# Weight indices laid out as 32 rows on four partitions each, decoded with 96 moving columns, marked one piece a unit

## The chip, the cores and the metric

One core of a Trainium2 chip. The time is that of the device in microseconds, as a median of runs. Five engines work side by side: TensorE (PE), VectorE (DVE), ScalarE (ACT), GpSimd (POOL) and SyncE (SP), which here only issues DMAs.

## The reference, cut to what matters

The input x has 1024 tokens (8 tiles of 128) of 256 channels, the context 1024 keys. What is computed:

```
x = x + tanh(g_xattn) * attention(layernorm(x), ctx)   # 16 heads of 16
      q, k, v quantised to 127 levels per head or column,
      softmax, probabilities quantised to 255 levels
x = x + tanh(g_ffn) * ffn(layernorm(x))
      w = lut[idx]                       # 16 entries; gate, up: 688 x 256, down: 256 x 688
      h = silu(x @ gate.T) * (x @ up.T)
      x_out = h @ down.T
```

The weights of the FFN exist only as integers 0 to 15 and a table of 16 floats. The kernel has to turn them into float weights itself.

## The kernel before, in words

The attention is a loop over 128 units: unit u is head u % 16 of token tile u // 16. For each unit PE computes scores of 128 queries by 1024 keys into a score buffer S (two PSUM banks), VectorE takes their extreme (max_unit), ScalarE the exponential with its sum (exp_unit), SyncE transposes the probabilities of two units with one DMA, and six units later PE multiplies them with v (times_v). There are two score buffers up to unit TRIPLE and three from there on; the third, S[2], is where weights are decoded before. Buffers of probabilities are three pairs up to about TRIPLE and six after it; the last three lie in the room of the spread indices. Each engine's program is written out by hand: after its step of unit u it calls beside(u), which holds all other work due in that unit. From tile 2 on the FFN of tile t - 2 runs there (gate_up, down), and needs gate and up weights at unit 34 and down weights at unit 46.

Decoding goes like this. The indices of a matrix are loaded as integers, cast to 16 bits, kept in DRAM (keep_indices) and read back by broadcasting DMAs (spread_indices, in chunks CHUNKS, at units SPREADS), so that each of 16 index rows lies on 8 partitions, each partition standing for two of the 16 table entries (VP = 2). VectorE compares the spread indices with the entry numbers (mark_places): one instruction per entry gives ones and zeros in 16 bits. PE takes 128 columns of these marks as stationary weights and moves the pickers over them: for each index row the table entry split in three 16-bit parts, so 3 x 16 = 48 columns. ScalarE copies the result from PSUM (store_parts), GpSimd adds the three parts (add_parts). The work is cut in 30 pieces; a piece is 20 matmuls for gate and up (12 for the last of a matrix) and 16 for down. PIECE_AT gives the unit in which VectorE marks a piece, three pieces in four units, 1 to 39; PE decodes it one unit later and ScalarE and GpSimd handle it two units later. TRIPLE is 44.

Because eight partitions of one row could not be laid next to each other, SPREAD_PARTS cuts each spread in three DMAs. At the start, before any data has landed, PE runs WARM = 36 dummy matmuls (keep_warm), then the key projections (project_k), whose results VectorE quantises.

Of the kernel before, what the change touches and what calls it, by code (L numbers as in the profile page):

```python
# [6 lines left out]
def gated_cross_attention_and_lut_ffn(  # L7
# [17 lines left out]
    fp32, fp16, bf16 = mybir.dt.float32, mybir.dt.float16, mybir.dt.bfloat16  # L25
# [21 lines left out]
    IR = 16  # L47
# [21 lines left out]
    PARTS = PG * CC * IR  # L69
    HOTS = 2  # L70
    NPAIR = 3
    TRIPLE = max(PIECE_AT) // 2 * 2 + 6
# [3 lines left out]
    WARM = 36  # L76
# [3 lines left out]
    with ExitStack() as ctx:  # L80
        def sb(name, shape, dt):
            return ctx.enter_context(nc.sbuf_tensor(name, shape, dt))
# [19 lines left out]
        spread = [sb(f"spread{i}", [P, IC], bf16) for i in range(2)]  # L102
# [30 lines left out]
        marks = sb("marks", [P, HOTS, VP, PG * C], bf16)  # L133
        hot = [[marks[:, i, v, :] for v in range(VP)] for i in range(HOTS)]
        parts = [sb(f"parts{i}", [P, 3, PARTS], fp32) for i in range(2)]
        same_part = sb("same_part", [P, 2 * IR], fp32)
# [41 lines left out]
        hT_last = spread[0][:, IC - 2 * FCH * P:IC].bitcast(fp32)  # L178
# [133 lines left out]
        def decode_bank(i):  # L312
# [3 lines left out]

        SPREAD_PARTS = ((slice(0, IR), slice(0, VG // 2), P // 4),
                        (slice(0, IR // 2), slice(VG // 2, VG), 0),
                        (slice(IR // 2, IR), slice(VG // 2, VG), 3 * P // 4))
# [15 lines left out]
        def _(sp):  # L335
# [4 lines left out]
            for rows, groups, first in SPREAD_PARTS:  # L340
                sp.dma_start(entry[first:first + 4 * (rows.stop - rows.start), :], lut[groups, :].unsqueeze(0).broadcast_to(
                    [rows.stop - rows.start, VG // 2, VP])).then_inc(s["in_entry"], 16)
# [43 lines left out]
            def spread_indices(m, c):  # L386
                sp.wait_ge(kept[m], 16)
                if m >= 2:
                    sp.wait_ge(s["hot_ready"], len([q for q in PIECES if q[0] <= m - 2]))
                cols = slice(CHUNKS[m][c], CHUNKS[m][c + 1])  # L390
                for rows, groups, first in SPREAD_PARTS:
# [41 lines left out]
        def _(pool):  # L433
# [68 lines left out]
            def add_parts(i):  # L502
                m, at, n, rows = PIECES[i]
                pool.wait_ge(s["parts_stored"], i + 1)
                if i == 0:
                    pool.wait_ge(s["cleared"], 3)
                p = parts[i % 2]
                if m < 2:
                    target = (wg, wu)[m][:, :, at * IR:(at + n) * IR]
                    part = lambda e: p[:, e, 0:CC * n * IR].rearrange("p (k o) -> p k o", k=CC)  # L510
# [34 lines left out]
            def beside(u):  # L545
                t, h = divmod(u, H)
                if u - 2 in PIECE_AT:
                    add_parts(PIECE_AT[u - 2])
# [46 lines left out]
        def _(act):  # L595
# [59 lines left out]
            def exp_unit(u):  # L655
                t, h = divmod(u, H)
                act.wait_ge(s["bias_ready"], u + 1)
                p, j = divmod(u, 2)
                if pair_turn(p) and j == 0:
                    act.wait_ge(probsT_landed[pair_buffer(p)], 16 * pair_turn(p))  # L660
                if u == TRIPLE:
                    act.wait_ge(s["hot_ready"], NP)
                if t >= 2 and h == 0:
                    act.wait_ge(s["o_step"], t - 1)
                nc.scalar.activation(probs[pair_buffer(p)][:, j, :], score_buffer(u)[:, :], ACT.Exp, bias=ebias[u % 3][:, :], scale=-1.0,  # L665
                                     accum_out=psum_of_exp[t % 2][:, h:h + 1]).then_inc(s["probs_ready"], 1)

            def store_parts(i):
                m, at, n, rows = PIECES[i]
# [3 lines left out]
                cols = (CC if m < 2 else 1) * n * IR  # L673
# [37 lines left out]
            def beside(u):  # L711
                t, h = divmod(u, H)
                if u - 2 in PIECE_AT:
                    store_parts(PIECE_AT[u - 2])
# [31 lines left out]
        def _(dve):  # L746
# [26 lines left out]
            def make_pickers():  # L773
                dve.wait_ge(s["consts"], 5)
                dve.wait_ge(s["in_entry"], 16 * (len(SPREAD_PARTS) + 1))
                nc.vector.tensor_copy(identh[:, :], ident[:, :]).then_inc(s["identh_ready"], 1)
                nc.vector.tensor_reduce(same_part[:, :], ident[:, :].rearrange("p (r v) -> p r v", v=VG // 2), AX.X, ALU.add).then_inc(s["entry_step"], 1)
# [5 lines left out]
                both = same_part[:, :].rearrange("p (h q c) -> p h q c", h=2, q=2)  # L783
                chain(nc.vector.tensor_tensor(same_row[:, :].rearrange("p (h c) -> p h c", h=2), both[:, :, 0, :], both[:, :, 1, :],
                                              ALU.add), "entry_step", 7)
# [47 lines left out]
            def mark_places(i):  # L833
                m, at, n, rows = PIECES[i]
                end = (at + n) * C if m < 2 else (at[1] + n) * F
                for c, first in enumerate(CHUNKS[m][:-1]):
                    if first < end:
                        dve.wait_ge(in_spread[m][c], 16 * len(SPREAD_PARTS))
                if i >= HOTS:
                    dve.wait_ge(s["weights_ready"], i - HOTS + 1)  # L840
                indices = spread[m % 2]
                for v in range(VP):
                    target = hot[i % HOTS][v]
                    if m < 2:
                        target, source = target[:, 0:n * C], indices[:, at * C:(at + n) * C]
                    else:
                        f, j = at
                        target = target[:, 0:n * rows].rearrange("p (j f) -> p j f", j=n)
                        source = indices[:, :].rearrange("p (j f) -> p j f", f=F)[:, j:j + n, f * P:f * P + rows]
                    last = nc.vector.tensor_scalar(target, source, group_sb[:, v:v + 1], None, ALU.is_equal)  # L850
                last.then_inc(s["hot_ready"], 1)
# [79 lines left out]
            def beside(u):  # L931
# [14 lines left out]
                if u in PIECE_AT:  # L946
                    mark_places(PIECE_AT[u])
# [43 lines left out]
        def _(pe):  # L991
# [172 lines left out]
            def decode_weights(i):  # L1164
                m, at, n, rows = PIECES[i]
                pe.wait_ge(s["hot_ready"], i + 1)
# [5 lines left out]
                if m < 2:  # L1172
                    chunks = [((g * C + k * P), (k * n + g)) for g in range(n) for k in range(CC)]
                else:
                    chunks = [(j * rows, j) for j in range(n)]
                for first, to in chunks:
                    target = decode_bank(i)[0:rows, 0:3 * PARTS].rearrange("p (e c) -> p e c", e=3)[:, :, to * IR:(to + 1) * IR]
                    for v in range(VP):
                        last = nc.tensor.matmul(target, hot[i % HOTS][v][:, first:first + rows], pickers[:, v, :, :],  # L1179
                                                start=(v == 0), stop=(v == VP - 1))  # L1180
                last.then_inc(s["weights_ready"], 1)

            def beside(u):
# [27 lines left out]
                if u - 1 in PIECE_AT:  # L1211
                    decode_weights(PIECE_AT[u - 1])
# [117 lines left out]
```

## Time and profile before

| | us |
|---|---|
| median of 3 runs | 299.43 (296.51 to 300.27) |
| the profiled execution | 295.92 |
| its span, first to last instruction | 294.2 |
| VectorE busy | 242.9 (83%) |
| PE busy | 240.5 (82%) |
| ScalarE busy | 206.5 (70%) |
| GpSimd busy | 153.4 (52%) |

The span is what the trace covers; 1.7 us lie around it. Busy shares are means over stages that are bound differently, so the rows below are cut by stage. In rows of PE the duration of a group runs from its first matmul's start to its last one's end, where the last one's latency is counted.

### The profile page before, as it was taken

The numbers are of one execution on the slowest core, as the hardware profiler recorded it, in microseconds if no ns is written. First come the engines' busy times: TensorE is split into PE (matmuls) and PEld (weight loads), VectorE is DVE, ScalarE is ACT, GpSimd is POOL, SyncE is SP. The second block draws the span as 40 slices with busy tenths as digits, with TensorE's granted clock in tenths as the row PEclk, the third lists the DMA queues.
The fourth block names the chain that finished last, engine by engine and source line by source line (L and its number), as shares of the span: only waits on it lengthen the run. The fifth ranks groups of instructions, "written<-read, shape, count | busy, mean of one in ns | idle before, by whom it ended". The sixth has DMA issues, their size and how long they took to land. (4 is left out here: it accounts for less than half of the span.)

```text
span 294.2 us, 7160 instructions
## 1 busy us (share of the span) xinstructions
PE 240.5 (82%) x2646; PEld 167.3 (57%) x2646; DVE 242.9 (83%) x507; ACT 206.5 (70%) x388; POOL 153.4 (52%) x287
## 2 busy tenths in 40 slices
PE   5999416666876658797999999989999989979996
PEld 5665104344544335565666756756756755758975
DVE  3369898899398987999799899989989989996513
ACT  0423409876675666668979989988997997996333
POOL 1337555575247433786757457538528544344330
PEclk9999955775555758689999999999999999999999
DMA  7549999899999999989979999999999999987001
GB/s 246 170 174 194 182 314 256 220 237 187 225 224 188 226 232 225 188 169 192 146 162 203 209 235 176 182 255 194 243 187 181 209 201 217 221 180 145 18 2 37
DMA packets 164630, 56.27 MB, mean 191 GB/s; under 512 B 159474, under 2 KB 162676, under 8 KB 163956
## 3 DMA queue, kind: packets, MB, share of 16 engines
q1 hardware_dynamic: 162016, 53.71, 92.9%
q10 hardware_dynamic: 2580, 2.10, 2.3%
q8 instruction: 21, 0.34, 0.5%
q14 instruction: 13, 0.11, 0.1%
HBM read 13.85 MB, written 2.11 MB: 54 GB/s over the span
## 5 line engine op out<-in xcount | busy, mean ns | idle before, releaser
L859 DVE TENSOR_SCALAR_CACHE_REDUCE ctxT_sb<-S 128x1024 f16<-128x1024 f32 x128 | 152.6, 1218 | 17.9 <-PE S L1068 17.2
L665 ACT ACTIVATE work<-S,ebias 128x1024 uint16<-128x1024 f32 x86 | 95.5, 1113 | 29.5 <-DVE ctxT_sb L859 17.2
L1068 PE MATMUL S<-keysT,qT 64*128 64x512 f16 x256 | 55.4, 432 | 30.4 <-ACT work L665 20.7
L665 ACT ACTIVATE spread<-S,ebias 128x1024 uint16<-128x1024 f32 x42 | 46.5, 1110 | 4.0 <-DVE ctxT_sb L859 3.9
L1068 PEld LDWEIGHTS S<-keysT,qT 64*128 64x128 f16 x256 | 12.4, 94 | 50.8 <-ACT work L665 26.9
L850 DVE TENSOR_SCALAR marks<-spread,group_sb 128x1280 bf16<-128x1280 bf16 (+3 forms) x60 | 34.5, 615 | 0.8 <-PE S L1179 0.8
L539 POOL TENSOR_TENSOR vT<-vT 128x256 f32<-128x256 f32 x21 | 15.3, 727 | 37.7 <-ACT vT L700 37.7
L515 POOL TENSOR_TENSOR parts<-parts 128x160 f32<-128x160 f32 (+3 forms) x30 | 16.2, 540 | 34.2 <-ACT parts L674 34.2
L1138 PE MATMUL B<-yT,wg 128*128 128x128 f32 x144 | 25.2, 297 | 1.2 <-ACT vT L700 0.6
L1179 PE MATMUL S<-pickers,marks 128*128 128x48 bf16 (+1 forms) x536 | 23.5, 203 | 0.1
L1179 PEld LDWEIGHTS S<-pickers,marks 128*128 128x128 bf16 (+1 forms) x536 | 21.1, 110 | 3.1 <-issue 1.8
L1138 PEld LDWEIGHTS B<-yT,wg 128*128 128x128 f32 x144 | 18.9, 190 | 6.0 <-ACT yT L687 2.4
L1138 PE MATMUL B<-yT,wu 128*128 128x128 f32 x144 | 22.0, 275 | 0.0
L1138 PEld LDWEIGHTS B<-yT,wu 128*128 128x128 f32 x144 | 19.0, 192 | 0.0
L1150 PE MATMUL B<-wd,vT 128*128 128x256 f32 x72 | 18.4, 392 | 0.0
L526 POOL TENSOR_SCALAR nt<-rs,half 128x1 f32<-128x1 f32 x21 | 7.6, 360 | 19.7 <-DVE rs L896 18.3
L665 ACT ACTIVATION_READ_ACCUMULATOR work<-S,ebias 128x1 f32 x86 | 17.0, 198 | 0.0
L1100 PEld LDWEIGHTS A<-vint,spread 128*128 128x128 f16 x336 | 11.6, 96 | 8.3 <-issue 6.2
L543 POOL TENSOR_TENSOR vT<-vT 128x256 f32<-128x256 f32 x21 | 15.3, 731 | 1.8
L1100 PEld LDWEIGHTS A<-vint,work 128*128 128x128 f16 x240 | 8.1, 99 | 14.3 <-DMA work<-work 7.7
L1100 PE MATMUL A<-vint,work 128*128 128x16 f16 x240 | 10.2, 172 | 7.3 <-DMA work<-work 6.8
L674 ACT COPY parts<-S 128x480 f32<-128x480 f32 (+3 forms) x30 | 15.3, 510 | 0.2 <-PE S L1179 0.2
(173 smaller groups left out, 454.2 us busy)
## 6 DMA issues: line engine op xcount, KB each, us to landing
spread<-idx_dram SPq DMA_DIRECT2D x2, 688.0 KB
spread<-idx_dram SPq DMA_DIRECT2D x4, 344.0 KB
idx_dram<-idx SPq DMA_DIRECT2D x3, 344.0 KB, 4.2
ctxT_sb<-ctxT SPq DMA_DIRECT2D x2, 512.0 KB, 4.4
out<-x_sb SPq DMA_DIRECT2D x8, 128.0 KB, 2.1
spread<-idx_dram SPq DMA_DIRECT2D x3, 320.0 KB
x_sb<-x ACTq DMA_DIRECT2D x1, 896.0 KB, 14.0
spread<-idx_dram SPq DMA_DIRECT2D x1, 736.0 KB
```

The lines of the kernel that those rows point to most:

```text
L515: pool.tensor_tensor(part(0), part(0), part(1), ALU.add).then_inc(s["sum_step"], 1)
L539: pool.tensor_tensor(gu[:, 1, :], gu[:, 0, :], gu[:, 1, :], ALU.mult).then_inc(s["gated_ready"], 1)
L543: pool.tensor_tensor(h, h, gu[:, 1, :], ALU.mult).then_inc(s["h_ready"], 1)
L665: nc.scalar.activation(probs[pair_buffer(p)][:, j, :], score_buffer(u)[:, :], ACT.Exp, bias=ebias[u % 3][:, :], scale=-1.0, accum_out=psum ...
L674: nc.scalar.copy(parts[i % 2][0:rows, :, 0:cols], decode_bank(i)[0:rows, 0:3 * PARTS].rearrange("p (e c) -> p e c", e=3)[:, :, 0:cols]).th ...
L850: last = nc.vector.tensor_scalar(target, source, group_sb[:, v:v + 1], None, ALU.is_equal)
L859: nc.vector.tensor_scalar(junk[:, u % 2, :], score_buffer(u)[:, :], math.log(PMAX), None, ALU.add, ALU.min, accum_out=ebias[u % 3][:, :]). ...
L1068: last = nc.tensor.matmul(score_buffer(u)[:, c * HALF:(c + 1) * HALF], qT[t % 2][c * R:(c + 1) * R, h, :], keysT[c * R:(c + 1) * R, h, :], ...
L1100: last = nc.tensor.matmul(O[:, h * D:(h + 1) * D], probsT[pair_buffer(p)][:, j, i, :].bitcast(fp16), vint[:, i, h * D:(h + 1) * D], start= ...
L1138: last = nc.tensor.matmul(bank[:, half, (c - a) * P:(c - a + 1) * P], w[:, k, c * P:(c + 1) * P], yT[:, k, :], start=(k == 0), stop=(k == ...
L1150: last = nc.tensor.matmul(down_bank(p), h[:, c * P:(c + 1) * P], wd[:, c, :], start=(c == 0), stop=(c == FCH - 1))
L1179: last = nc.tensor.matmul(target, hot[i % HOTS][v][:, first:first + rows], pickers[:, v, :, :], start=(v == 0), stop=(v == VP - 1))
```

## The change

Index rows are 32 instead of 16 (IR), each on four neighbouring partitions (VG = 4), and each partition stands for four table entries (VP = 4). The spread tensor has half the columns, and every spread is one DMA of half the bytes instead of three. The host lays the indices out so that a block's columns are contiguous for every matrix, 128 columns at a time. The pickers have 3 x 32 = 96 columns. Marks are made in 16 blocks (MARKS) of up to 1280 columns and four entries; a block holds two pieces (one at a matrix's end), and each unit marks half of the entries. The number of pieces (30), of matmuls (536) and the size of each piece's result stay. Pieces are marked in units 1 to 30, one a unit; DECODE_AT gives the unit in which PE decodes, 3 to 32. TRIPLE becomes 38. WARM becomes 52. The spreads are issued at units 3, 7, 12 and 18 instead of 5, 11, 17 and 24. The place of hT_last moves behind the room of the late probabilities.

```diff
-    IR = 16
+    IR = 32
+    RC = IR // CC
-    GS = F // IR
+    GS = F // RC
+    DG = C // IR
     PG = 5
-    JG = 8
-    PIECES = [(m, a, min(PG, GS - a), P) for m in range(2) for a in range(0, GS, PG)] + \
-             [(2, (f, j), JG, P if f < FCH - 1 else FR) for j in range(0, C // IR, JG) for f in range(FCH)]
+    MG = 2 * PG
+    MARKS = [(m, a * P, min(MG, GS - a) * P) for m in range(2) for a in range(0, GS, MG)] + \
+            [(2, f * DG * P, DG * (P if f < FCH - 1 else FR)) for f in range(FCH)]
+    NM = len(MARKS)
+    JG = DG // 2
+    PIECES = [(m, a, min(PG, GS - a), P, m * -(-GS // MG) + a // MG, a % MG * P) for m in range(2) for a in range(0, GS, PG)] + \
+             [(2, (f, j), JG, rows, 2 * -(-GS // MG) + f, j * rows) for f in range(FCH) for rows in (P if f < FCH - 1 else FR,)
+              for j in range(0, DG, JG)]
-    CHUNKS = ((0, 2 * PG * C, 5 * PG * C, IC), (0, 4 * PG * C, IC), (0, IC // 2, IC))
-    SPREADS = {5: (1, 0), 11: (1, 1), 17: (2, 0), 24: (2, 1)}
-    PIECE_AT = {1 + 4 * i // 3: i for i in range(NP)}
+    CHUNKS = ((0, MG * P, 3 * MG * P, IC), (0, 2 * MG * P, IC), (0, FCH // 2 * DG * P, IC))
+    SPREADS = {3: (1, 0), 7: (1, 1), 12: (2, 0), 18: (2, 1)}
+    PIECE_AT = {1 + i: i for i in range(NP)}
+    UNIT_OF = {i: u for u, i in PIECE_AT.items()}
+    DECODE_AT = {}
+    for piece in range(NP):
+        ready = max(UNIT_OF[q] for q in range(NP) if PIECES[q][4] == PIECES[piece][4]) + 1
+        DECODE_AT[max([ready] + [u + 1 for u in DECODE_AT])] = piece
-    TRIPLE = max(PIECE_AT) // 2 * 2 + 6
+    TRIPLE = max(DECODE_AT) // 2 * 2 + 6
-    WARM = 36
+    WARM = 52
...
-                for rows, groups, first in SPREAD_PARTS:
-                    n = rows.stop - rows.start
-                    sp.dma_start(spread[m % 2][first:first + 4 * n, cols], idx_dram[m, rows, cols].unsqueeze(1).broadcast_to(
-                        [n, VG // 2, cols.stop - cols.start])).then_inc(in_spread[m][c], 16)
+                sp.dma_start(spread[m % 2][:, cols], idx_dram[m, :, cols].unsqueeze(1).broadcast_to(
+                    [IR, VG, cols.stop - cols.start])).then_inc(in_spread[m][c], 16)
...
+            def mark_places(b, entries):
+                m, first, width = MARKS[b]
+                for c, column in enumerate(CHUNKS[m][:-1]):
+                    if column < first + width:
+                        dve.wait_ge(in_spread[m][c], 16)
+                if b >= HOTS:
+                    dve.wait_ge(s["weights_ready"], len([q for q in PIECES if q[4] <= b - HOTS]))
+                for v in entries:
+                    last = nc.vector.tensor_scalar(hot[b % HOTS][v][:, 0:width], spread[m % 2][:, first:first + width],
+                                                   group_sb[:, v:v + 1], None, ALU.is_equal)
+                if VP - 1 in entries:
+                    last.then_inc(s["hot_ready"], 1)
...
-                if u - 1 in PIECE_AT:
-                    decode_weights(PIECE_AT[u - 1])
+                if u in DECODE_AT:
+                    decode_weights(DECODE_AT[u])
```

In decode_weights the 48 or 96 columns are pickers[:, v, :, :], and the inner loop over entries has 4 steps instead of 2, the outer one half as many.

## Rows read from the trace of the kernel before

**Rows 1.** The page's slices: the clock granted to PE, 40 slices, in tenths

```profile
PEclk9999955775555758689999999999999999999999
```

**Rows 2.** Stages: length, busy PE, PEld, DVE, ACT, POOL, clock, DMA share, GB/s

```profile
42.78:121.65 78.87, 52.33 (x721) 33.38 (x722) 67.53 (x132) 54.95 (x101) 41.08 (x76) 0.61 1.12 226
121.65:145.13 23.48, 20.77 (x319) 15.20 (x316) 21.08 (x38) 19.18 (x41) 18.37 (x33) 0.90 1.03 163
...
152.25:175.30 23.05, 21.79 (x237) 15.00 (x236) 21.89 (x47) 21.68 (x42) 13.73 (x25) 1.00 1.03 205
```

**Rows 3.** Timeline of VectorE: the maximum of units 0, 32 and 41

```profile
42.78 1.22 DVE L859 TENSOR_SCALAR_CACHE_REDUCE ctxT_sb<-S 128x1024 f16<-128x1024 f32 x1
...
121.65 1.21 DVE L859 TENSOR_SCALAR_CACHE_REDUCE ctxT_sb<-S 128x1024 f16<-128x1024 f32 x1
...
139.46 1.21 DVE L859 TENSOR_SCALAR_CACHE_REDUCE ctxT_sb<-S 128x1024 f16<-128x1024 f32 x1
```

**Rows 4.** Marking alone (VectorE, L850) by stage: busy, clock, DMA share, GB/s

```profile
42.78:121.65 78.87, 27.48 (x48) 0.61 1.12 226
121.65:145.13 23.48, 6.99 (x13) 0.90 1.03 163
```

**Rows 5.** Timeline of VectorE: start, us, what [idle before and its releaser]

```profile
64.14 1.57 DVE L850 TENSOR_SCALAR marks<-spread,group_sb 128x1280 bf16<-128x1280 bf16 x2
...
69.48 0.75 DVE L850 TENSOR_SCALAR marks<-spread,group_sb 128x768 bf16<-128x768 bf16 x2 [0.28 <-PE S L1179]
...
72.74 1.01 DVE L850 TENSOR_SCALAR marks<-spread,group_sb 128x1280 bf16<-128x1280 bf16 x2
78.73 1.22 DVE L859 TENSOR_SCALAR_CACHE_REDUCE ctxT_sb<-S 128x1024 f16<-128x1024 f32 x1 [4.99 <-PE S L1068]
...
121.26 0.47 DVE L850 TENSOR_SCALAR marks<-spread,group_sb 128x384 bf16<-128x384 bf16 x2
```

**Rows 6.** Waits in units 0 to 31: us in total, times, longest

```profile
ACT work L665 <- DMA work<-work: 10.7, 4, 3.8
DVE ctxT_sb L859 <- PE S L1068: 9.9, 7, 5.0
```

**Rows 7.** Timeline of PE: decoding at full clock, and a unit at half

```profile
52.14 0.67 PE L1179 MATMUL S<-pickers,marks 128*128 128x48 bf16 x20
...
92.34 0.61 PE L1068 MATMUL S<-keysT,qT 64*128 64x512 f16 x2 [0.91 <-ACT work L665]
...
93.12 0.96 PE L1179 MATMUL S<-pickers,marks 128*128 128x48 bf16 x20
94.01 0.61 PE L1068 MATMUL S<-keysT,qT 64*128 64x512 f16 x2
```

**Rows 8.** Timeline of the front: PE, and VectorE's first waits for it

```profile
1.95 4.02 PE L994 MATMUL S<-identb 128*128 128x128 bf16 x36 [1.95 <-POOL ident L439]
8.00 3.75 PE L1001 MATMUL A<-wkv_sb,ctxT_sb 128*128 128x256 f32 x8 [2.02 <-DMA wkv_sb<-Wkv]
...
13.07 3.78 PE L1001 MATMUL B<-wkv_sb,ctxT_sb 128*128 128x256 f32 x8
...
17.77 1.99 PE L1001 MATMUL S<-wkv_sb,ctxT_sb 128*128 128x256 f32 x8
...
13.18 0.69 DVE L795 TENSOR_REDUCE kmax<-A 128x32 f32<-128x512 f32 x1 [4.28 <-PE A L1007]
...
17.88 0.69 DVE L795 TENSOR_REDUCE kmax<-B 128x32 f32<-128x512 f32 x1 [2.23 <-PE B L1007]
...
40.08 1.03 PE L1068 MATMUL S<-keysT,qT 64*128 64x512 f16 x4 [7.42 <-DMA qT<-qparts]
```

**Rows 9.** Timeline of the sync queue: a spread, a transposition behind it, one alone

```profile
62.82 2.06 SPq L393 DMA_DIRECT2D spread<-idx_dram  x3
65.01 6.04 SPq L370 DMA_TRANSPOSE work<-work  x1
...
119.78 1.94 SPq L370 DMA_TRANSPOSE zq_both<-work  x1
```

More of the change, by code:

```diff
@@ L101, in gated_cross_attention_and_lut_ffn @@
         group_sb = sb("group_sb", [P, VP], fp32)
-        spread = [sb(f"spread{i}", [P, IC], bf16) for i in range(2)]
+        spread = [sb(f"spread{i}", [P, 2 * NPAIR * KEYS + (1 - i) * 2 * FCH * P], bf16) for i in range(2)]
         ident = sb("ident", [P, P], fp32)
@@ L176, in gated_cross_attention_and_lut_ffn @@
         hT = vT[:, 1, 0:FCH * P]
-        hT_last = spread[0][:, IC - 2 * FCH * P:IC].bitcast(fp32)
+        hT_last = spread[0][:, 2 * NPAIR * KEYS:2 * NPAIR * KEYS + 2 * FCH * P].bitcast(fp32)
         bias_row = vT[0:1, 0, 0:2 * C]
@@ L339, in _ @@
             sp.dma_start(idx_sb[0], idx[0, :, :]).then_inc(in_idx[0], 16)
-            for rows, groups, first in SPREAD_PARTS:
-                sp.dma_start(entry[first:first + 4 * (rows.stop - rows.start), :], lut[groups, :].unsqueeze(0).broadcast_to(
-                    [rows.stop - rows.start, VG // 2, VP])).then_inc(s["in_entry"], 16)
+            sp.dma_start(entry[:, :], lut.unsqueeze(0).broadcast_to([IR, VG, VP])).then_inc(s["in_entry"], 16)
             sp.dma_start(group_sb[:, :], group).then_inc(s["in_entry"], 16)
@@ L388, in spread_indices @@
                 if m >= 2:
-                    sp.wait_ge(s["hot_ready"], len([q for q in PIECES if q[0] <= m - 2]))
+                    sp.wait_ge(s["hot_ready"], len([q for q in MARKS if q[0] <= m - 2]))
                 cols = slice(CHUNKS[m][c], CHUNKS[m][c + 1])
-                for rows, groups, first in SPREAD_PARTS:
-                    n = rows.stop - rows.start
-                    sp.dma_start(spread[m % 2][first:first + 4 * n, cols], idx_dram[m, rows, cols].unsqueeze(1).broadcast_to(
-                        [n, VG // 2, cols.stop - cols.start])).then_inc(in_spread[m][c], 16)
+                sp.dma_start(spread[m % 2][:, cols], idx_dram[m, :, cols].unsqueeze(1).broadcast_to(
+                    [IR, VG, cols.stop - cols.start])).then_inc(in_spread[m][c], 16)
             def store(t):
@@ L502, in add_parts @@
             def add_parts(i):
-                m, at, n, rows = PIECES[i]
+                m, at, n, rows = PIECES[i][0:4]
                 pool.wait_ge(s["parts_stored"], i + 1)
@@ L508, in add_parts @@
                 if m < 2:
-                    target = (wg, wu)[m][:, :, at * IR:(at + n) * IR]
-                    part = lambda e: p[:, e, 0:CC * n * IR].rearrange("p (k o) -> p k o", k=CC)
+                    target = (wg, wu)[m][:, :, at * RC:(at + n) * RC].rearrange("p k (g r) -> p g k r", r=RC)
+                    part = lambda e: p[:, e, 0:n * IR].rearrange("p (g k r) -> p g k r", k=CC, r=RC)
                 else:
@@ L546, in beside @@
                 t, h = divmod(u, H)
-                if u - 2 in PIECE_AT:
-                    add_parts(PIECE_AT[u - 2])
+                if u - 1 in DECODE_AT:
+                    add_parts(DECODE_AT[u - 1])
                 if h == XBIAS:
@@ L668, in store_parts @@
             def store_parts(i):
-                m, at, n, rows = PIECES[i]
+                m, at, n, rows = PIECES[i][0:4]
                 act.wait_ge(s["weights_ready"], i + 1)
@@ L672, in store_parts @@
                     act.wait_ge(s["weights_stored"], i - 1)
-                cols = (CC if m < 2 else 1) * n * IR
+                cols = n * IR
                 nc.scalar.copy(parts[i % 2][0:rows, :, 0:cols],
@@ L712, in beside @@
                 t, h = divmod(u, H)
-                if u - 2 in PIECE_AT:
-                    store_parts(PIECE_AT[u - 2])
+                if u - 1 in DECODE_AT:
+                    store_parts(DECODE_AT[u - 1])
                 if u in X_UNITS:
@@ L831, in round_v @@
                     nc.vector.tensor_scalar(vT[:, m, :], vT[:, m, :], vinv[:, m:m + 1], ROUND, ALU.mult, ALU.add).then_inc(s["vrounded"], 1)
[L833 to L851, printed above, removed]
+            def mark_places(b, entries):
[10 more added lines that the diff above has]
+                    last.then_inc(s["hot_ready"], 1)
             def max_unit(u):
@@ L946, in beside @@
                 if u in PIECE_AT:
-                    mark_places(PIECE_AT[u])
+                    block = PIECES[PIECE_AT[u]][4]
+                    of_block = [q for q in range(NP) if PIECES[q][4] == block]
+                    n = VP // len(of_block)
+                    mark_places(block, range(of_block.index(PIECE_AT[u]) * n, (of_block.index(PIECE_AT[u]) + 1) * n))
             split_biases()
@@ L1164, in decode_weights @@
             def decode_weights(i):
-                m, at, n, rows = PIECES[i]
-                pe.wait_ge(s["hot_ready"], i + 1)
+                m, at, n, rows, block, first = PIECES[i]
+                pe.wait_ge(s["hot_ready"], block + 1)
                 if i == 0:
@@ L1171, in decode_weights @@
                     pe.wait_ge(s["parts_stored"], i - 1)
[L1172 to L1177, printed above, removed]
+                for g in range(n):
+                    target = decode_bank(i)[0:rows, 0:3 * PARTS].rearrange("p (e c) -> p e c", e=3)[:, :, g * IR:(g + 1) * IR]
                     for v in range(VP):
-                        last = nc.tensor.matmul(target, hot[i % HOTS][v][:, first:first + rows], pickers[:, v, :, :],
-                                                start=(v == 0), stop=(v == VP - 1))
+                        last = nc.tensor.matmul(target, hot[block % HOTS][v][:, first + g * rows:first + (g + 1) * rows],
+                                                pickers[:, v, :, :], start=(v == 0), stop=(v == VP - 1))
                 last.then_inc(s["weights_ready"], 1)
@@ L1302 @@
     c = a["x"].shape[-1]
-    rows_of_16 = lambda i: i.reshape(-1, 16, i.shape[1]).transpose(1, 0, 2).reshape(128, -1)
-    p = np.arange(128)
-    group = p % 4 + 4 * (p // 32 % 3 == 0)
+    up_rows = lambda i: i.reshape(-1, 16, c // 128, 128).transpose(2, 1, 0, 3).reshape(128, -1)
+    turned = a["L0_ffn_down_idx"].reshape(c // 32, 32, -1).transpose(1, 0, 2)
+    down_rows = np.concatenate([turned[:, :, f:f + 128].reshape(32, -1) for f in range(0, turned.shape[2], 128)], axis=1)
+    group = np.arange(128)[:, None] % 4 + 4 * np.arange(4)[None, :]
     arrays = {
@@ L1317 @@
         "bp": a["L0_xattn_bp"],
-        "lut": np.ascontiguousarray(a["L0_ffn_lut"].reshape(-1, 8).T),
-        "idx": np.stack([rows_of_16(a["L0_ffn_gate_idx"]), rows_of_16(a["L0_ffn_up_idx"]),
-                         rows_of_16(a["L0_ffn_down_idx"])]),
-        "group": np.stack([group, group + 8], axis=1).astype(np.float32),
+        "lut": np.ascontiguousarray(a["L0_ffn_lut"].reshape(-1, 4).T),
+        "idx": np.stack([up_rows(a["L0_ffn_gate_idx"]), up_rows(a["L0_ffn_up_idx"]), down_rows.reshape(128, -1)]),
+        "group": group.astype(np.float32),
     }
```

18 lines of the change are left out of this document (6 added, 12 removed).

## The prediction

> **What bounds the kernel now.** I read the utilisation slices first, then a table by stage, then the order of VectorE's work, its waits, and last PE, the front and the sync queue. The slices [rows 1] show TensorE's granted clock at full in the front, mostly at its half level (1.2 GHz) while weights are decoded, and at full (2.4 GHz) from there on. The table [rows 2] has three stages: units 0 to 31 take 78.87 us (VectorE busy 67.53, granted clock 0.61), units 32 to 43 take 23.48 us (VectorE 21.08), and 16 later units, 48 to 63, take 23.05 us, which is 1.44 a unit. The bounds are the starts of a unit's maximum, as of units 0 and 32 in [rows 3]. So decoding costs about a microsecond a unit over the later rate, and nearly all of it is VectorE: marking takes 27.48 us in the first stage and 6.99 us in the second [rows 4].
>
> VectorE is not quite gapless: 78.87 - 67.53 = 11.34 us idle in the first stage. The waits [rows 6] give 9.9 us of it to scores that came late, and 10.7 us in which ScalarE's exponential waited for a DMA transposition that frees a buffer of probabilities. The largest single gap, 4.99 us ahead of unit 14 [rows 5], is that chain: transposition late, exponential late, scores late. The sync queue [rows 9] shows why: a spread (three DMAs) holds the queue 2.06 us, and the transposition issued behind it takes 6.04 us to issue, against 1.94 us for one with no spread near it.
>
> **Marking.** It covers as many columns as before (four entries over half the width), so its price stays. What moves is when: all 30 pieces are now marked in units 1 to 30, so the 6.99 us of the second stage moves into the first. Twelve instructions are now 384 columns wide, where there were four of 768 and four of 384: 8 x 0.235 - 4 x 0.375 = +0.4 us [rows 5]. Some pairs of 1280 columns take 1.01 us and some 1.55 [rows 5]; the long ones have GpSimd's adding of parts beside them. Thirty pairs at the one price would be 30 us, at the other 47; each piece brings its own adding as before, so I keep the sum of [rows 4], 34.5, which lies between. First stage: +7.4 us. (The Trainium skill, SBUF — State Buffer, section on who interferes with whom, says that the port pair shared by VectorE and GpSimd is an exclusive lock and the loser waits. The two durations agree with that. By it, marking in every unit instead of three of four gives GpSimd more chances to collide, which speaks against the change, with the 47 us as the limit.)
>
> **Spreads.** Half the bytes and one DMA in place of three: the queue is held some 0.7 us instead of 2.06, and the transposition behind it has half as much queued ahead of it, so of 6.04 - 1.94 = 4.1 us about half goes. That is 3.4 us less delay at each of the four spreads in the loop. On the end it is worth only what turns into VectorE's idle: the 4.99 us gap and some of the smaller ones, of 9.9 us in all [rows 6]. I take 6.5; the bounds are 0 and 9.9. The earlier issue slots (units 3, 7, 12, 18) put the first spread of the second matrix behind the keeping of its indices in unit 1; the queue may wait a microsecond there, covered by the six units between a transposition and its use. What is late next is VectorE's own work.
>
> **Decoding on PE.** 536 matmuls as before, with 96 moving columns instead of 48. At half clock 20 of 48 take 0.96 us, at full 0.67 [rows 7]. Nothing in the trace moves 96 columns over such weights. The nearest rows are the dummies: 36 of 128 columns in 4.02 us [rows 8], 106 ns each after the last one's latency of 0.31; three quarters of it is 80 ns, so a piece costs 20 x 80 + 180 = 1.78 us at half clock. Halved that is 0.98 at full. The lower bound is no change, if loading weights already sets the pace; I take the columns, 0.8 us more at half clock and 0.3 at full. (The Trainium skill, TensorE: Matmul & The Clock Gate, section on the back-to-back issue gap, gives N columns at 1.2 GHz in a row of matmuls, which is also 80 ns for 96.)
>
> Is that covered? At half clock a unit on PE is now 92.34 to 94.01 [rows 7]: scores and times-v 0.78 us, decoding 0.89, in sum 1.67; it becomes 2.46. VectorE needs (67.53 + 7.4) / 32 = 2.34 us a unit. So at half clock PE is just the later one, and gapless. Gapless work is what stood ahead of the rise in [rows 8]: PE worked on from 8.00 us, its second key projection took 3.78 us, and its third 1.99. At full clock I scale the unit as the decoding of [rows 7], 0.67 to 0.96: 1.7 of 2.34 us, PE busy 0.73. In between lie the first stage before, 52.33 / 78.87 = 0.66 at a clock of 0.61, and the second, 0.88 at 0.90 [rows 2]. I expect the clock to be mostly full in the decoding, with short spells at half that cost some 1.5 us. (The same page, section on the clock gate, says that the default is the throttled state and that activity releases it. With the trace's prices that gives the gain of the third rival below.) First stage: 78.87 + 7.4 - 6.5 + 1.5 = 81.3 us, +2.4.
>
> **Third buffer from unit 38.** Units 32 to 43 now hold no marking and no spread. Units 38 to 43 go at the later rate, 6 x 1.44 = 8.6 us. Units 32 to 37 have two buffers, and gate and up matmuls sit on PE between them. Their ends are the later rate, 1.44 us a unit, and that of units 41 to 43 before, which had two buffers and no marking: 139.46 to 145.13 [rows 2, 3], 1.89 a unit. I take 1.6: 9.6 us. Sum 18.2 against 23.48: -5.2, bounds -6.2 and -3.5. From unit 44 on nothing changes.
>
> **Front.** The dummies run from 1.95 to 5.97 us and PE then waits 2.02 us for weights; the first two key projections run at half clock (3.75 and 3.78 us), the third at full (1.99) [rows 8]. 16 more dummies at 106 ns end at 7.7 us, still before 8.00, so they cost nothing. If that gap is nearly closed, PE's steady work begins at 1.95 instead of 8.00, and the rise may come before both: 1.76 + 1.79 = 3.55 us less, and a little more for the bias matmuls behind each. VectorE waits for exactly these (4.28 and 2.23 us [rows 8]) and has hardly a gap from 17.88 to unit 0 at 42.78. The sync queue carries the keys' and queries' transpositions to 40.07 and can follow by some 3 us, helped by two fewer issues. Bounds 0 and, with the bias matmuls, some 4.4; I take 3.5. The pickers grow from 96 to 384 elements and one small addition goes: nothing.
>
> **Sum.** +2.4 - 5.2 - 3.5 = -6.3 us: a span of 287.9 and 289.6 us for the profiled execution, which took 295.92. The three runs shown have a median 3.5 us above that; I carry the difference: 299.43 - 6.3 = 293.1, so 293.0.
>
> **Rivals.** (1) PE becomes the bound, on the slower side: the clock stays at half. Place: the first stage. PE then needs 32 x 0.78 + 30 x 1.68 plus some 14 us of projections and transpositions = 89 us, against 81.3, and each late score stalls VectorE, some 3 us more. It decides once a unit on PE stays above VectorE's 2.34 us. With no gain in front: 299.43 + 2.4 + 10.7 - 5.2 = 307; with half of one, 305. For it: 0.61 granted so far. Against it: gapless work is what precedes a rise. (2) The stalls aren't the spreads': the DMA engines are at a share above 1 without them too (1.03 in the later units [rows 2]). Then the 6.5 us stay: 299.5. (3) All goes well: the clock stays full, waiting for scores nearly ends (3 us more), front -4.4, second stage -6.2: 287.5. (4) The dummies change nothing, all else as forecast: 296.5. This is also the case that a part doesn't do what it says.
>
> **How the numbers follow.** Forecast 0.35, rival 1 0.12, rival 2 0.17, rival 3 0.20, rival 4 0.16. Two per cent, about what a measurement of this kernel tells from no change, is 6 us, so the forecast lies at the border: its own half, rival 3 and a little of the fourth make 0.48 faster. Slower by over 2% (305.4) is part of rival 1, 0.09; the rest is 0.43. Range 286 to 303: it cuts the worse half of rival 1 and the best of rival 3.
>
> **What would show it.** Unit 0 at 39 us and the second key projection at about 2 us: front right. No gap of VectorE above 2 us between units 1 and 31, and a transposition behind a spread issued in 4 us: spreads right. Granted clock above 0.8 in the first stage and 20 decoding matmuls in about 1 us: PE right; a clock of 0.6 with PE busy throughout is rival 1. Units 32 to 43 in 18 us: third buffer right. The forecast is wrong if marking beside GpSimd grows, or the transpositions cannot keep 1.5 us a unit in units 32 to 43.

## The result and the profile after

The changed kernel takes 287.5 us (median of 4 runs, 286.18 to 287.83) against 298.16 beside it (296.51 to 300.27): a ratio of 0.967, 95% interval 0.963 to 0.972, faster. Forecast were 293.0 us and 286 to 303. The profiled execution takes 287.43 us with a span of 285.7, where the one before took 295.92 with 294.2, so 8.5 us less; the forecast for this pair was 6.3. All ratios here and below take executions within 1.5% of the fastest of their kernel; the traced executions of e1, e2, e3 and e9 lie above that, so their stages from unit 44 on enter no comparison of kernels.

The clock's slices, answering to [rows 1]. The nines at the very start don't show the clock there, in either kernel: the dummies begin at 106 ns each, which is half clock. The prediction's first paragraph takes them for full clock; its part on the front reads the durations, rightly.

```profile
PEclk9999555997898689999999999999999999999999
```

By stage, from the starts of the maxima of units 0, 32 and 44:

| stage | before | after | difference | forecast |
|---|---|---|---|---|
| front, up to unit 0 | 42.78 | 37.49 | -5.3 | -3.5 |
| units 0 to 31 | 78.87 | 80.72 | +1.9 | +2.4 |
| units 32 to 43 | 23.48 | 18.27 | -5.2 | -5.2 |
| from unit 44 to the end | 149.1 | 149.2 | +0.1 | 0 |

The same table by stage as [rows 2], of the changed kernel; columns are length, busy PE, PEld, DVE, ACT, POOL, clock, DMA share, GB/s:

```profile
37.49:118.21 80.72, 60.09 (x831) 43.51 (x831) 76.04 (x148) 57.62 (x107) 44.88 (x82) 0.82 0.84 177
118.21:136.48 18.27, 15.59 (x184) 11.02 (x184) 14.81 (x28) 16.18 (x33) 14.16 (x27) 1.00 0.92 154
...
143.68:167.07 23.39, 22.46 (x248) 15.55 (x247) 21.96 (x46) 21.69 (x42) 13.76 (x25) 1.00 1.11 201
```

In the first stage VectorE is now busy 76.04 of 80.72 us, so its idle time fell from 11.3 to 4.7 us; the granted clock rose from 0.61 to 0.82; and the share of the DMA engines fell from 1.12 to 0.84. This share adds up the time of every packet, so it can exceed 1 and doesn't say how near to full the engines are: in the last row it is 1.11, and these 16 units take 23.39 us where they took 23.05 at 1.03. Marking alone, answering to [rows 4]:

```profile
37.49:118.21 80.72, 36.55 (x64) 0.82 0.84 177
118.21:136.48 18.27, 0.00 (x0) 1.00 0.92 154
```

It takes 36.55 us instead of 34.47. The waits, answering to [rows 6] (us in total, times, longest), no longer name a DMA at all. What is left on VectorE are waits for PE, one of 2.3 us before marking and two before a maximum:

```profile
DVE marks L847 <- PE S L1177: 2.3, 1, 2.3
DVE ctxT_sb L858 <- PE S L1070: 1.7, 2, 1.1
```

The front, PE's timeline, answering to [rows 8]: the clock is full before the first key projection, and 52 dummies end 0.2 us ahead of it.

```profile
1.95 4.82 PE L996 MATMUL S<-identb 128*128 128x128 bf16 x52 [1.95 <-POOL ident L447]
6.97 1.97 PE L1003 MATMUL A<-wkv_sb,ctxT_sb 128*128 128x256 f32 x8 [0.21 <-DMA wkv_sb<-Wkv]
...
9.62 1.99 PE L1003 MATMUL B<-wkv_sb,ctxT_sb 128*128 128x256 f32 x8
...
34.77 1.03 PE L1070 MATMUL S<-keysT,qT 64*128 64x512 f16 x4 [7.59 <-DMA qT<-qparts]
```

Decoding, answering to [rows 7]: a piece with 96 columns at full clock, and one at half.

```profile
55.13 1.01 PE L1177 MATMUL S<-pickers,marks 128*128 128x96 bf16 x20
...
64.75 1.81 PE L1177 MATMUL S<-pickers,marks 128*128 128x96 bf16 x20
66.49 0.61 PE L1070 MATMUL S<-keysT,qT 64*128 64x512 f16 x2
```

The sync queue, answering to [rows 9]: a spread holds it for 0.98 us and the next transposition is issued in 2.89. Over the four spreads at units 3, 7, 12 and 18 the next transposition takes 4.33, 3.19, 2.89 and 1.86 us; in the kernel before it took 6.04 to 6.70.

```profile
72.47 0.98 SPq L401 DMA_DIRECT2D spread<-idx_dram  x1
76.73 2.89 SPq L380 DMA_TRANSPOSE work<-work  x1
```

### The profile page after: what moved, and what is told of

Its sections match the earlier page's. It is cut to its first block and busy times, and to the rows that moved or that the text cites. A ratio compares the mean times of both kernels' runs of the same rounds, so it can differ in the third digit from the quotient of the medians.

```text
span 285.7 us, 7178 instructions
## 1 busy us (share of the span) xinstructions
PE 240.5 (84%) x2662; PEld 172.3 (60%) x2662; DVE 245.3 (86%) x510; ACT 206.9 (72%) x388; POOL 152.8 (54%) x287
## 5 line engine op out<-in xcount | busy, mean ns | idle before, releaser
L673 ACT ACTIVATE work<-S,ebias 128x1024 uint16<-128x1024 f32 x80 | 88.7, 1111 | 26.6 <-DVE ctxT_sb L858 26.2
L1070 PE MATMUL S<-keysT,qT 64*128 64x512 f16 x256 | 52.4, 409 | 31.2 <-ACT work L673 21.3
L673 ACT ACTIVATE spread<-S,ebias 128x1024 uint16<-128x1024 f32 x48 | 53.1, 1111 | 3.0 <-DVE ctxT_sb L858 2.9
L847 DVE TENSOR_SCALAR marks<-spread,group_sb 128x1280 bf16<-128x1280 bf16 (+2 forms) x64 | 36.5, 614 | 2.4 <-PE S L1177 2.3
L1177 PE MATMUL S<-pickers,marks 128*128 128x96 bf16 (+1 forms) x536 | 33.1, 225 | 0.5
L1177 PEld LDWEIGHTS S<-pickers,marks 128*128 128x128 bf16 (+1 forms) x536 | 29.1, 109 | 3.6 <-issue 2.7
L523 POOL TENSOR_TENSOR parts<-parts 128x160 f32<-128x160 f32 (+3 forms) x30 | 14.6, 488 | 29.3 <-ACT parts L682 29.3
L1140 PE MATMUL B<-yT,wg 128*128 128x128 f32 x144 | 25.2, 297 | 1.7 <-ACT yT L695 0.9
L1102 PEld LDWEIGHTS A<-vint,spread 128*128 128x128 f16 x384 | 13.1, 96 | 9.6 <-issue 7.9
L1102 PE MATMUL A<-vint,spread 128*128 128x16 f16 x384 | 16.2, 170 | 1.4 <-ACT qz L647 0.7
L1152 PEld LDWEIGHTS B<-wd,vT 128*128 128x128 f32 x72 | 12.7, 190 | 1.2
```

The costliest lines, as they stand in the source:

```text
L847: last = nc.vector.tensor_scalar(hot[b % HOTS][v][:, 0:width], spread[m % 2][:, first:first + width], group_sb[:, v:v + 1], None, ALU.is_e ...
L1070: last = nc.tensor.matmul(score_buffer(u)[:, c * HALF:(c + 1) * HALF], qT[t % 2][c * R:(c + 1) * R, h, :], keysT[c * R:(c + 1) * R, h, :], ...
L1102: last = nc.tensor.matmul(O[:, h * D:(h + 1) * D], probsT[pair_buffer(p)][:, j, i, :].bitcast(fp16), vint[:, i, h * D:(h + 1) * D], start= ...
L1140: last = nc.tensor.matmul(bank[:, half, (c - a) * P:(c - a + 1) * P], w[:, k, c * P:(c + 1) * P], yT[:, k, :], start=(k == 0), stop=(k == ...
L1152: last = nc.tensor.matmul(down_bank(p), h[:, c * P:(c + 1) * P], wd[:, c, :], start=(c == 0), stop=(c == FCH - 1))
L1177: last = nc.tensor.matmul(target, hot[block % HOTS][v][:, first + g * rows:first + (g + 1) * rows], pickers[:, v, :, :], start=(v == 0), s ...
```

## The experiments

Every run is given as the ratio of its time to that of the kernel before, timed beside it, with its 95% interval; the changed kernel had 0.967 (0.963 to 0.972). A trace shows one execution, and executions of one kernel differ by up to 9 us: the traced one of e10 took 294.37 us where the median is 299.57, that of e3 303.61 where it is 298.69. Where a trace and a ratio disagree, the ratio tells what an edit is worth.

### e1 and e2: the dummies, in either kernel

```diff
-    WARM = 52        # e1, in the changed kernel
+    WARM = 36
-    WARM = 36        # e2, in the kernel before
+    WARM = 52
```

> The changed kernel with 36 dummies in place of 52, nothing else. Theory (the earlier rise of the clock in the front, which brought unit 0 from 42.78 to 37.49 us, comes from the dummies): the first two key projections are back at 3.7 to 3.8 us each, unit 0 starts at 41 to 42 us, the ratio to the kernel before is 0.978 to 0.985 instead of 0.967. Rival (the front is shorter by the smaller table and index transfers, and the dummies do little): unit 0 stays below 39 us and the ratio at 0.965 to 0.971.

> The kernel before with 52 dummies, nothing else. Theory: the dummies alone bring 3 to 4.5 us in the front: unit 0 at 38 to 39.5 us, ratio 0.985 to 0.990. Rival (dummies do little without the smaller transfers): ratio 0.995 to 1.005, unit 0 at 41 us or later.

Measured: e1 0.9735 (0.967 to 0.980), e2 1.001 (0.998 to 1.005). In e1 the first key projection is at half clock (3.65 us), the second at full, unit 0 starts at 41.15, as the theory had it. The ratio lies between the theory's (0.978 to 0.985) and the rival's (0.965 to 0.971), and its interval overlaps that of the changed kernel. In e2 both projections are at full clock and unit 0 starts at 39.59, close to the theory, and yet the kernel is no faster. The stages of e2:

```profile
39.59:123.99 84.40, 55.43 (x735) 34.75 (x734) 67.03 (x131) 54.09 (x101) 39.35 (x72) 0.56 1.14 221
123.99:148.41 24.42, 21.45 (x306) 15.81 (x303) 21.05 (x40) 19.05 (x40) 18.50 (x33) 0.83 0.87 155
```

It started 3.2 us earlier than [rows 2] and ended unit 31 2.3 us later, with VectorE idle 17.4 us. In this trace the front gain was given back in the decoding. The theory for e2 had the front right and the ratio wrong, its rival the other way round.

### e3 and e10: all of the schedule, the old layout

```diff
-    PIECE_AT = {1 + 4 * i // 3: i for i in range(NP)}
+    PIECE_AT = {1 + i: i for i in range(NP)}
-    SPREADS = {5: (1, 0), 11: (1, 1), 17: (2, 0), 24: (2, 1)}
+    SPREADS = {3: (1, 0), 7: (1, 1), 12: (2, 0), 18: (2, 1)}
-    TRIPLE = max(PIECE_AT) // 2 * 2 + 6
+    TRIPLE = 38
-    WARM = 36        # e10 only
+    WARM = 52
```

> The kernel before with the new schedule alone: one piece marked a unit, spreads at units 3, 7, 12, 18, third buffer from unit 38; 16 index rows, three DMAs a spread, 48 columns, 36 dummies stay. Theory A (the schedule gives the 5 us of units 32 to 43 whatever the layout, and the layout is worth what the spreads stalled, some 5 us): units 32 to 43 take about 18.3 us, units 0 to 31 take 85 us or more, ratio 0.995 to 1.01. Rival B (the schedule alone is the gain, and the layout only goes with it): units 0 to 31 take 80 to 82 us and the ratio is 0.98 to 0.985.

> The kernel before with the new schedule and 52 dummies: all of the change but the layout (16 index rows, full spreads in three DMAs, 48 columns). Theory (without the smaller spreads the DMA engines hold the decoding back and take both gains): unit 0 at 38 to 40 us, units 0 to 31 at 89 us or more, ratio 0.995 to 1.01. Rival (schedule and dummies help together): ratio 0.985 or less.

Measured: e3 1.002 (0.998 to 1.006), e10 1.0015 (0.996 to 1.007). e10 is all of the change but the layout, and it is worth nothing. The stages of e3, then of e10:

```profile
44.75:133.79 89.04, 56.99 (x847) 38.06 (x847) 74.94 (x144) 57.56 (x108) 45.98 (x84) 0.60 1.09 205
133.79:153.00 19.21, 17.36 (x174) 11.93 (x173) 14.84 (x28) 15.97 (x32) 13.44 (x25) 0.78 0.92 159
```

```profile
37.28:125.31 88.03, 57.38 (x847) 38.18 (x847) 76.07 (x144) 57.57 (x108) 45.90 (x84) 0.62 1.09 212
125.31:143.89 18.58, 16.80 (x172) 11.62 (x173) 14.83 (x28) 15.93 (x32) 13.38 (x25) 0.82 0.91 159
```

e3 came as theory A had it, with 19.21 us instead of 18.3 in units 32 to 43. In e10 the ratio came, and both times lie just under the theory's: unit 0 starts at 37.28, earlier than in the changed kernel, and units 32 to 43 take 18.58 us against 18.27 there. The difference is in units 0 to 31: 88.03 us against 80.72, with the same 76 us of work on VectorE. The waits in that stretch of e10:

```profile
ACT work L665 <- DMA work<-work: 8.5, 2, 6.1
DVE ctxT_sb L859 <- PE S L1068: 6.3, 3, 3.3
...
ACT work L665 <- DMA ctxT_sb<-work: 3.6, 2, 2.8
ACT work L665 <- DMA zq_both<-work: 3.5, 1, 3.5
```

15.6 us of waiting for transpositions, none in the changed kernel. The share times the length is the time that packets took, per DMA engine: 88 us in the first stage before (1.12 x 78.87), 96 us in e10, 68 us after.

### e4 and e9: the third buffer, and the schedule in the new layout

```diff
-    TRIPLE = max(DECODE_AT) // 2 * 2 + 6      # e4, e9
+    TRIPLE = 44
-    PIECE_AT = {1 + i: i for i in range(NP)}  # e9 only
+    PIECE_AT = {1 + 4 * i // 3: i for i in range(NP)}
-    SPREADS = {3: (1, 0), 7: (1, 1), 12: (2, 0), 18: (2, 1)}
+    SPREADS = {5: (1, 0), 11: (1, 1), 17: (2, 0), 24: (2, 1)}
```

> The changed kernel with the third score buffer from unit 44 instead of 38. Theory (marking gone from units 38 to 43 is what makes them fast, the third buffer adds to it): units 38 to 43 take 10 to 11.5 us instead of 8.56, ratio 0.972 to 0.977. Rival (VectorE's own work of 1.14 us a unit sets the pace with either number of buffers): units 38 to 43 stay at 8.5 to 9 us, ratio 0.965 to 0.969.

> The changed kernel (new layout, 96 columns, 52 dummies) with the timing of the kernel before: three pieces marked in four units up to unit 39, spreads at units 5, 11, 17, 24, third buffer from unit 44. Theory (VectorE's work up to unit 43 is the same wherever marking stands, so the schedule is worth little once the DMA engines have room): units 0 to 31 take 72 to 75 us, units 32 to 43 22 to 24.5, in sum 95.5 to 99 against 99.0, ratio 0.962 to 0.975. Rival (ending the marking early and the third buffer from unit 38 are worth the 5 us that units 32 to 43 lost): sum 102 us or more, ratio 0.98 or more.

Measured: e4 0.979 (0.972 to 0.986), e9 0.975 (0.967 to 0.983). In e4 units 38 to 43 take 9.97 us instead of 8.56, just under the theory's 10 to 11.5: the third buffer is worth 1.4 us by the trace. The ratio lies a little over the theory's and says 1% or 3 us; what makes the rest I didn't find. The old schedule in the new layout:

```profile
38.77:112.92 74.15, 54.78 (x721) 38.46 (x721) 68.70 (x136) 55.12 (x102) 41.85 (x74) 0.80 0.97 194
112.92:138.16 25.24, 23.61 (x315) 18.49 (x314) 21.00 (x40) 19.61 (x40) 19.27 (x35) 0.87 0.84 144
```

99.4 us for the 44 units against 99.0 in the changed kernel. So by this one trace the schedule, third buffer included, moves VectorE's work about and shortens the two stages by half a microsecond. The interval of e9 includes the changed kernel's ratio, and the rival (0.98 or more) didn't come. The expected sum was just exceeded because units 32 to 43 took 25.2 us.

### e5, e6 and e12: the changed kernel again, its spreads doubled, its spreads cut in three

```diff
                 sp.dma_start(spread[m % 2][:, cols], ...).then_inc(in_spread[m][c], 16)
+                ...
+                        sp.wait_ge(in_spread[m - 1][b], 48)          # e6: the spreads of the matrix before have landed
+                for r in range(2):                                   # e6: same bytes again, to a spare tile
+                    sp.dma_start(spare[64 * r:64 * r + 64, cols], idx_dram[m, 16 * r:16 * r + 16, cols]...)
...
+                for a, b in ((0, 16), (16, 24), (24, 32)):           # e12: in place of the one DMA
+                    sp.dma_start(spread[m % 2][4 * a:4 * b, cols], idx_dram[m, a:b, cols]...)
```

> The changed kernel again, as the base of the runs beside it on the same chip. Both theories: ratio 0.963 to 0.972.

> The changed kernel with every spread followed by two more DMAs of together the same bytes into a spare tile, waited for like the first: the bytes and the number of DMAs of the kernel before, in the new layout and schedule. Theory (what the layout brings is free time of the DMA engines): ScalarE again waits 8 to 15 us for transpositions in units 0 to 31, this stage takes 86 to 90 us instead of 80.7, ratio 0.985 to 1.0. Rival (the layout's gain comes from PE's clock or from VectorE): the stage stays at 80 to 82 us, ratio 0.966 to 0.973.

> The changed kernel with each spread cut in three DMAs (16, 8 and 8 rows), the bytes unchanged. Theory (bytes count, not the queue's time to issue): the queue is held some 1.9 us by a spread instead of 0.6, units 0 to 31 stay at 80 to 82 us, ratio 0.966 to 0.974. Rival (the hold of the queue is what delayed the transpositions): the stage takes 83 us or more.

Measured: e5 0.971 (0.967 to 0.975), e6 0.981 (0.977 to 0.985), e12 0.969 (0.965 to 0.974). First stage of e5, of e6, then of e12:

```profile
38.32:119.27 80.95, 62.41 (x831) 44.74 (x831) 75.81 (x149) 57.71 (x107) 45.09 (x82) 0.77 0.84 178
```

```profile
37.41:122.27 84.86, 63.06 (x831) 45.71 (x831) 75.71 (x149) 57.72 (x107) 45.55 (x82) 0.76 1.07 224
```

```profile
37.84:118.55 80.71, 60.64 (x833) 43.95 (x831) 75.61 (x146) 57.68 (x107) 44.62 (x80) 0.80 0.94 187
```

Three DMAs with the same bytes cost nothing. Twice the bytes, issued as three DMAs, cost 3.9 us of the stage and a per cent of the ratio. (The wait that e6 adds is small: the three DMAs held the queue 1.8 to 2.2 us together, once 2.7.) Behind a spread a transposition again takes long to issue, here 5.87 us:

```profile
65.78 0.60 SPq L402 DMA_DIRECT2D spread<-idx_dram  x1
66.49 1.17 SPq L408 DMA_DIRECT2D spare<-idx_dram  x2
67.75 5.87 SPq L381 DMA_TRANSPOSE ctxT_sb<-work  x1
```

Yet the loss is about half of what separates e10 from the changed kernel (7.3 us of the stage), and a third of the 3% between their ratios, though the stage moves as many bytes as in e10 (224 GB/s over 84.86 us against 212 over 88.03). Stage and ratio fell short of the theory (86 to 90 us, 0.985 to 1.0), and the waits for transpositions come to 4.7 us only, less than the 8 to 15 I expected. So bytes are shown as one cause, and the slow issue alone isn't enough for the whole loss. The other 3 us of the stage go with something else of the old layout (longer rows in each DMA, the order of pieces), which I did not separate.

### e7 and e8: the columns that PE moves

```diff
+                for n_extra in range(20 if m < 2 else 16):           # e7, before each piece's decoding
+                    nc.tensor.matmul(decode_bank(i)[:, 0:48], hot[i % HOTS][0][:, 0:P], pickers[:, 0, :, :], start=True, stop=True)
...
+                        half = IR if v == 0 else IR // 2             # e8
-                        last = nc.tensor.matmul(target, ..., pickers[:, v, :, :], ...)
+                        last = nc.tensor.matmul(target[:, :, 0:half], ..., pickers[:, v, :, 0:half], ...)
```

> The kernel before with as many dummy matmuls of 48 columns ahead of each piece's decoding as the piece has, so that PE moves 96 columns a step: PE's load of the changed kernel without its layout. Theory (PE's clock in the decoding is not what counts, the DMA engines are): granted clock in units 0 to 31 rises from 0.61 to 0.75 or more and the ratio stays at 0.995 to 1.01. Rival (the higher clock is a good part of the gain): stage shorter by 3 us or more, ratio 0.98 to 0.99.

> The changed kernel with 48 columns in three of the four matmuls of each step (entries 1 to 3 are left out for index rows 16 to 31, so half of the decoded weights are incomplete). Theory (VectorE is the bound of the decoding, PE and its clock are covered): granted clock in units 0 to 31 falls from 0.82 to 0.6 to 0.7, the stage stays at 80 to 82 us, ratio within 0.004 of the changed kernel's. Rival (96 columns cost time on PE): stage 77 to 79 us. Second rival (they bring time by the clock): stage 83 us or more.

Measured: e7 1.0105 (1.007 to 1.015), e8 0.973 (0.970 to 0.977). First stage of e7, then of e8:

```profile
37.90:123.06 85.16, 60.71 (x1177) 45.03 (x1175) 68.41 (x130) 55.37 (x103) 41.28 (x74) 0.76 1.13 220
```

```profile
39.68:119.94 80.26, 59.09 (x831) 40.30 (x831) 76.24 (x148) 57.72 (x107) 45.74 (x82) 0.66 0.88 179
```

Dummy columns lift the clock from 0.61 to 0.76, and the kernel is 1% slower for them; fewer columns lower it from 0.77 (e5) to 0.66 and lose nothing (0.973 against 0.971). Within these levels PE's clock in the decoding doesn't set the time. With the old layout and schedule unit 31 ended at 121.65, 123.99 and 123.06 us, whether unit 0 began at 42.78, 39.59 (e2) or 37.90 (e7). That holds for the old schedule only: with the old layout and the new schedule the stage took 89.04 and 88.03 us from 44.75 and 37.28 (e3, e10), so by these two traces an earlier start did end earlier there. With the new layout and schedule it is 79.7 to 81.0 us long wherever it begins (37.49 to 41.15), e6 apart. Why the end stood still in three traces is open.

### e11: dummies in PE's wait for the queries

```diff
             for m in V_ORDER:
                 project_v(m)
+            pe.wait_ge(s["kint_ready"], 3)
+            keep_warm(S[2], 110)
```

> The changed kernel with 110 more dummies between the v projections and the first scores, where PE waits for the queries' transposition: the clock should be full when unit 0 begins. Theory (VectorE is the bound; only its short waits for PE at half clock, 1.12 us at unit 3 and 2.32 at unit 10, can go): units 0 to 31 at 78.5 to 80.5 us, ratio 0.962 to 0.972. Rival (the clock early in the decoding counts for more): 77 us or less, ratio below 0.96.

Measured: 0.982 (0.975 to 0.988), so slower than e5, which neither side expected. The stage is 80.86 us as ever, unit 3 still waits 1.02 us and unit 10 1.80. Of the rest the trace shows 1.3 us more after unit 43 (150.4) and unit 0 at 38.97, 0.7 us later than in e5. Why the median lies 3 us higher is open.

No run found a version that beats the changed kernel; e12 equals it.

## Why the prediction was right, point by point

**Sign and size.** 6.3 us were forecast for the pair of profiled executions and 8.5 came. The medians moved by 10.7. The other 2 are the last step: I carried 3.5 us, by which the kernel before stood above its profiled execution, to the kernel after, whose profiled execution then was its median. The profiled execution of the kernel before was simply a low one: beside the runs its median was 297.2 to 298.5. The range held the result with 1.5 us to spare. 287.5 is also the figure of rival 3, but its parts add up to 286.7, and two of them (a full clock, units 32 to 43 at -6.2) did not come. And the chance of 0.48 for faster than 2% holds 0.105 of rival 4's 0.16, which is more than the little that it is said to be.

**Front, forecast -3.5, came -5.3.** The mechanism held in the front itself. Over all 14 traces: with 52 dummies the first key projection took 1.95 to 2.13 us in ten of ten, with up to 1.4 us between the last dummy and the projection; with 36 it took 3.65 to 3.75 in three of four, those with 2.0 us or more between; the fourth (e7) had 1.3. Two things happened in the three. In e1 and e3 the granted clock was full from 5.5 and 5.7 us, and half again from 9.0 and 9.1. In the kernel before it never rose under the dummies: 4.02 us for 36 is 106 ns each to the last. The term was mis-sized because the weights' landing moved too: the first projection began at 6.97 us instead of 8.00, and at 6.68 to 9.93 over all traces, so about a microsecond of the difference is of the single execution. Unit 0 starts at 37.3 to 39.7 us with 52 dummies and at 37.9 to 44.8 with 36.

**Marking, forecast +7.4, came +9.0** (36.55 - 27.48 = 9.07). The twelve narrow instructions were costed at 0.235 us from a row where nothing was beside them, and took 0.54 on average:

```profile
L847 DVE TENSOR_SCALAR marks<-spread,group_sb 128x1280 bf16<-128x1280 bf16 x32 | 19.7, 656 | 2.3 <-PE S L1177 2.3
L847 DVE TENSOR_SCALAR marks<-spread,group_sb 128x1024 bf16<-128x1024 bf16 x20 | 11.0, 590 | 0.0
L847 DVE TENSOR_SCALAR marks<-spread,group_sb 128x384 bf16<-128x384 bf16 x12 | 5.8, 538 | 0.0
```

The timeline separates them: eight had GpSimd instructions beside them, and four of these took 2.23 us; the other four had none, and two took 0.55.

```profile
60.98 2.23 DVE L847 TENSOR_SCALAR marks<-spread,group_sb 128x384 bf16<-128x384 bf16 x4
60.90 0.67 POOL L505 TENSOR_TENSOR qparts<-qq,qparts 128x256 f16<-128x256 f32 x1
...
113.61 0.55 DVE L847 TENSOR_SCALAR marks<-spread,group_sb 128x384 bf16<-128x384 bf16 x2
```

So the slow ones were held up; this fits the exclusive port pair of the Trainium skill (SBUF — State Buffer, on who interferes with whom), which the prediction named as speaking against the change. The 1280 wide ones got no longer (19.7 us for 32 against 21.1 before).

**Spreads, forecast -6.5.** With PE's spells at half clock (+1.5) the forecast for VectorE's idle time was -5.0, and -6.7 came (11.34 to 4.68). The row that carried this, 6.04 against 1.94 us behind a spread, named the right place. Of the delay behind a spread not half went but about three quarters (3.1 us on average over the four, from 6.2). One sign failed narrowly: a gap of 2.3 us is left on VectorE, and it waits for PE.

**PE, 0.8 us more a piece at half clock and 0.3 at full.** 1.81 and 1.01 us against 0.96 and 0.67; scaling 128 columns gave 1.78 and 0.98. The clock rose to 0.82 in this trace, but to 0.77 when the same kernel was traced again (e5): at half for 36 and 46% of the stage, in spells of up to 14 us, which is more than the short spells of the forecast. Rival 1, PE at half clock as the bound, did not come: e8 at 0.66 lost nothing. But rival 3's idea that the clock brings time isn't shown by any run either. Rival 2, that the stalls would stay, did not come: no wait for a transposition is left. Its argument, a share above 1, doesn't tell (1.11 in later units of the changed kernel).

**Units 32 to 43, forecast -5.2, came -5.2** (9.71 and 8.56 us for the two halves, forecast 9.6 and 8.6). The 1.6 us a unit of the first half was a choice between 1.44 and 1.89, and that it was met so closely is luck.

**What the parts are worth.** The prediction's terms, added for each run's part of the change, against what was measured:

| run | parts | by the terms | measured |
|---|---|---|---|
| e2 | dummies | 0.988 | 1.001 (0.998 to 1.005) |
| e3 | schedule | 1.007 | 1.002 (0.998 to 1.006) |
| e10 | dummies, schedule | 0.996 | 1.0015 (0.996 to 1.007) |
| e9 | layout, dummies | 0.972 | 0.975 (0.967 to 0.983) |
| e1 | layout, schedule | 0.991 | 0.9735 (0.967 to 0.980) |
| after | all three | 0.979 | 0.967 (0.963 to 0.972) |
| e5 | the same again | 0.979 | 0.971 (0.967 to 0.975) |

Two terms were wrong in size, and their errors partly cancelled. The dummies were priced at 3.5 us, the full gain of the front, as if every microsecond of it reached the end. In the old layout that is excluded (e2; e10 against e3). In the new layout e1 leaves 0.3 to 0.7% for them, with intervals that include both nothing and the forecast, so whether they count once the layout is in stays open. The layout was priced at 5.0 us (6.5 less 1.5). Adding it brings 2.6 to 3.5% whatever else is changed (e2 to e9, e3 to e1, e10 to after), which is 8 to 10 us, and 7.3 us of the first stage by the traces. So the sign was right and the gain partly in the wrong places: nearly all of it is the layout's. The layout alone, with the old schedule and 36 dummies, was not run.

## What to carry to other kernels

When a change is a bundle, run it without each of its parts, and run the parts without the rest: here the layout carries 8 to 10 us in every combination that was run, and neither the dummies nor the schedule can be told from nothing. A stage that gets shorter in a trace is not yet a gain of the kernel: unit 0 started 3 to 5 us earlier with the new dummies, and the old layout was no faster for it. The cheap-looking edit that halves the bytes of a broadcast (here of the indices) came with the layout and is shown as a part of its gain, a third to a half. And dummies for the clock should reach up to the real work: with gaps of 2.0 to 4.0 us after 36 of them the next projection ran at half clock, with gaps up to 1.4 us at full.

## What the runs showed of the hardware

- TensorE's granted clock went back to half late in the kernel in four of 14 traces, for 3.4 to 10.2 us, somewhere between 164 and 265 us (e1, e2, e4, e9); in the 7 us before it fell PE was busy 74 to 78%. These took 151.9 to 153.8 us from unit 44 to the end against 148.7 to 149.3 in eight others. But e7 took 151.3 and e11 150.4 without such a fall, and 3.4 us at half clock can't cost the 2.7 us of e1 and e4 by itself, so the fall isn't shown to be the cause.
- 110 dummies of 128 columns, each with its own load of weights, took 6.30 us at full clock in e11, 57 ns each; 20 of 96 columns took 1.01 us.
- On the sync queue a transposition takes 6.0 to 6.7 us to issue behind a spread of full size (the kernel before, units 5 to 24), 5.3 to 7.0 behind one of half the size whose bytes are doubled (e6), 2.9 to 4.3 behind one of half the size, alone 1.9. The behind-half figure is that of the changed kernel's first three of the four spreads at units 3, 7, 12 and 18; behind its last one it is 1.9 too.
